# Context quad in four pieces, matmuls on ones, shared roots, z in other PSUM banks

## The edit

The first context quad is loaded, cast and split in four pieces instead of two, and the first product waits piece by piece. The constants come in one load, behind the key weights; context rows and x rows come on the other queue, before the value weights. Fourteen matmuls on ones run before the first product. VectorE now computes var + eps, the negated means and the group's scale and shift; GpSimd keeps the power -1/2 (and one multiply). The low parts of the feed-forward weight are interleaved with the roots. Four of the z products (batches 2 to 5) move to the banks of g and f, and some units of the second quad change places.

```diff
-PZ_ORDER = (("z", range(4)), ("p", range(4)), ("x", range(4)), ...
-            ("z", range(4, 8)), ("x", range(4, 8)), ("l", range(4, 8)))
+PZ_ORDER = (("z", (0, 1)), ("p", range(4)), ("x", range(4)), ...
+            ("z", (6, 7)), ("x", range(4, 8)), ("l", range(4, 8)))
+GF_ORDER = (("z", (2, 3)), ("g", range(4)), ("f", range(4)), ("g", range(4, 8)), ("z", (4, 5)), ("f", range(4, 8)))
+CTX_PARTS = [(0, slice(k, k + 1)) for k in range(KC)] + [(1, slice(k, k + 2)) for k in range(0, KC, 2)]
...
 # SyncE
-                context_in(0, 0)
-                context_in(0, 1)
+                for u in range(KC):
+                    context_in(u)
+                rows_in(cs, ctx, 0, c_in)
+                rows_in(xs, x, 0, x_in)
                 for u in range(K_UNITS, KV_UNITS):
                     sp.dma_start(chunk(kv_raw, u, KV_UNIT), chunk(w_kv, u, KV_UNIT)).then_inc(kv_in[u], 16)
-                rows_in(xs, x, 0, x_in)
+                rows_in(cs, ctx, 1, c_in)
                 rows_in(xs, x, 1, x_in)
...
 # GpSimd
                 def ln_root(i, ready, done):
                     pool.wait_ge(ready, i + 1)
-                    s.done(nc.gpsimd.tensor_scalar(var_eps[:, at], mv[:, at, 1], EPS, None, ALU.add))
-                    s.done(nc.gpsimd.tensor_scalar(shift[:, at], mv[:, at, 0], -1.0, None, ALU.mult))
-                    s.settle()
                     s.done(nc.gpsimd.tensor_tensor(rstd[:, at], var_eps[:, at], minus_half[:, 0:2], ALU.pow))
                     s.settle()
                     nc.gpsimd.tensor_tensor(shift[:, at], shift[:, at], rstd[:, at], ALU.mult).then_inc(done, 1)
...
-                group_affine(0)
-                dense_low()
+                group_root(0)
+                dense_low(0, 2)
                 ln_root(0, ln1_mv, ln1_rstd)
+                dense_low(2, 3)
                 ln_root(1, ln1_mv, ln1_rstd)
+                dense_low(3, 4)
...
 # ScalarE
-                act.dma_start(consts_sb[:, 0:2 * P], consts[:, 0:2 * P]).then_inc(wz_in, 16)
                 for u in range(1, K_UNITS):
                     act.dma_start(chunk(kv_raw, u, KV_UNIT), chunk(w_kv, u, KV_UNIT)).then_inc(kv_in[u], 16)
...
-                act.dma_start(consts_sb[:, 2 * P:6 * P + 2], consts[:, 2 * P:6 * P + 2]).then_inc(const_in, 16)
+                act.dma_start(consts_sb[:], consts).then_inc(const_in, 16)
+                high(kv_split, kv_in, kv_raw, kv_hi, 0, 1, KV_UNIT)
+                context_high(0, KC)
+                high(kv_split, kv_in, kv_raw, kv_hi, 1, K_UNITS, KV_UNIT)
                 act.wait_ge(wzt_mm, 1)
                 nc.scalar.copy(wzt_sb[:], bank(GN_BANK, P)).then_inc(wzt_out, 1)
-                high(kv_split, kv_in, kv_raw, kv_hi, 0, 1, KV_UNIT)
-                context_high(0)
-                high(kv_split, kv_in, kv_raw, kv_hi, 1, KV_UNITS, KV_UNIT)
-                projected(0, 1)
+                projected(0, 2)
+                normalise(0, ln0_rstd, ln0_done)
                 z_copy(0, 2)
-                normalise(0, ln0_rstd, ln0_done)
-                projected(1, 2)
+                high(kv_split, kv_in, kv_raw, kv_hi, K_UNITS, KV_UNITS, KV_UNIT)
...
 # TensorE
+                def keep_running(count):
+                    pe.wait_ge(step, 1)
+                    for n in range(count):
+                        nc.tensor.matmul(bank(GN_BANK, P), k_ones[:], k_ones[:], start=True, stop=True)
...
+                keep_running(14)
+                project(0, 1)
                 context_weights()
-                project(0, 2)
+                project(1, 2)
                 z(0, 2)
                 project(2, 3)
                 z(2, QUAD)
...
-                project(CTX_END[0] + 6, CTX_END[1])
                 for b in (4, 5):
                     p_product(b)
                     g_product(b)
                 turn("l", 0)
                 turn("l", 1)
+                project(CTX_END[0] + 6, CTX_END[1])
                 for b in (6, 7):
                     p_product(b)
                     g_product(b)
                 turn("l", 2)
                 turn("l", 3)
-                z(QUAD, B)
+                z(QUAD, QUAD + 2)
                 project(CTX_END[1], CTX_END[1] + 1)
+                z(QUAD + 2, B)
+                project(CTX_END[1] + 1, CTX_END[1] + 2)
                 group_sums(1)
-                project(CTX_END[1] + 1, CTX_END[1] + 2)
+                project(CTX_END[1] + 2, CTX_END[1] + 3)
                 deviation_sums(1)
```

More of the change, by code:

```diff
@@ L54 @@
 CTX_END, KV_END, Q_END, N_PROJ = [ENDS[0], ENDS[1]], [ENDS[2], ENDS[4]], [ENDS[3], ENDS[5]], len(PROJ)
-PZ_ORDER = (("z", range(4)), ("p", range(4)), ("x", range(4)), ("p", (4, 5)), ("l", (0, 1)), ("p", (6, 7)), ("l", (2, 3)),
-            ("z", range(4, 8)), ("x", range(4, 8)), ("l", range(4, 8)))
+PZ_ORDER = (("z", (0, 1)), ("p", range(4)), ("x", range(4)), ("p", (4, 5)), ("l", (0, 1)), ("p", (6, 7)), ("l", (2, 3)),
+            ("z", (6, 7)), ("x", range(4, 8)), ("l", range(4, 8)))
 PZ_USES = [(kind, b) for kind, batches in PZ_ORDER for b in batches]
-GF_USES = [(kind, b) for i in range(QUADS) for kind in "gf" for b in range(i * QUAD, i * QUAD + QUAD)]
+GF_ORDER = (("z", (2, 3)), ("g", range(4)), ("f", range(4)), ("g", range(4, 8)), ("z", (4, 5)), ("f", range(4, 8)))
+GF_USES = [(kind, b) for kind, batches in GF_ORDER for b in batches]
+CTX_PARTS = [(0, slice(k, k + 1)) for k in range(KC)] + [(1, slice(k, k + 2)) for k in range(0, KC, 2)]
 TURNED = [use for use in PZ_USES if use[0] in "xl"]
@@ L74, in gf_bank, with z_bank, products @@
     return GF_BANK[GF_USES.index((kind, b)) % 2]
+def z_bank(b):
+    return gf_bank("z", b) if ("z", b) in GF_USES else pz_bank("z", b)
 def spilled(u):
     return 16 * sum(1 if PROJ[n][0] == "V" else 2 for n in range(u % SLOTS, u + 1, SLOTS))
-def products(nc, out, pairs):
+def products(nc, out, pairs, ready=None):
     last = None
@@ L86, in products @@
     for i, ((lh, ll), (rh, rl)) in enumerate(pairs):
+        if ready:
+            ready(i)
         nc.tensor.matmul(out, lh, rh, start=(i == 0), stop=False)
@@ L185, in sems @@
             return [sem(n) for n in names.split()]
-        key_first, wz_in, const_in, ffn_in, fbias_in, kernel_in, bias_in = sems("key_first wz_in const_in ffn_in fbias_in kernel_in bias_in")
+        key_first, const_in, ffn_in, fbias_in, kernel_in, bias_in = sems(
+            "key_first const_in ffn_in fbias_in kernel_in bias_in")
         o_in = [sem(f"o_in{u}") for u in range(O_UNITS)]
         x_in, c_in = ([sem(f"{n}{i}") for i in range(B // 2)] for n in ("x_in", "c_in"))
-        ctx_in = [sem(f"ctx_in{i}") for i in range(2 * QUADS)]
+        ctx_in = [sem(f"ctx_in{u}") for u in range(len(CTX_PARTS))]
         kv_in, q_in = [sem(f"kv_in{u}") for u in range(KV_UNITS)], [sem(f"q_in{u}") for u in range(Q_UNITS)]
@@ L261, in rows_in, with context_in @@
                         .then_inc(arrived[i], 16)
-                def context_in(i, half):
-                    at = slice(2 * half, 2 * half + 2)
-                    sp.dma_start(hid_raw[i][:, at], ctx_quads[i, :, at]).then_inc(ctx_in[2 * i + half], 16)
+                def context_in(u):
+                    i, at = CTX_PARTS[u]
+                    sp.dma_start(hid_raw[i][:, at], ctx_quads[i, :, at]).then_inc(ctx_in[u], 16)
                 def query_weights(first, last):
@@ L440, in _ @@
                 s.done(nc.gpsimd.memset(magic[:, 1:2], -MAGIC))
+                s.settle()
                 def ln_root(i, ready, done):
@@ L494, in dense_scaled, with dense_low @@
                             .then_inc(ffn_scaled, 1)
-                def dense_low():
-                    pool.wait_ge(ffn_scaled, KC)
-                    for k in range(KC):
+                def dense_low(first, last):
+                    for k in range(first, last):
                         pool.wait_ge(ffn_high, k + 1)
@@ L540, in _ @@
                 ln_root(0, ln0_mv, ln0_rstd)
+                low(kv_split, kv_raw, kv_hi, kv_lo, K_UNITS, K_UNITS + 1, KV_UNIT)
                 ln_root(1, ln0_mv, ln0_rstd)
-                low(kv_split, kv_raw, kv_hi, kv_lo, K_UNITS, KV_UNITS, KV_UNIT)
+                low(kv_split, kv_raw, kv_hi, kv_lo, K_UNITS + 1, KV_UNITS, KV_UNIT)
                 sums(0, 4)
                 dense_scaled()
-                group_affine(0)
-                dense_low()
+                group_root(0)
+                dense_low(0, 2)
                 ln_root(0, ln1_mv, ln1_rstd)
+                dense_low(2, 3)
                 ln_root(1, ln1_mv, ln1_rstd)
+                dense_low(3, 4)
                 biases(0, 2)
@@ L558, in _ @@
                 low(q_split, q_raw, q_hi, q_lo, 2, 5)
-                group_affine(1)
+                group_root(1)
                 ln_root(2, ln1_mv, ln1_rstd)
@@ L592, in high, with context_high @@
                         nc.scalar.copy(chunk(dst, u, unit), chunk(raw, u, unit)).then_inc(split[HI], 1)
[L594 to L597, removed]
```

(136 more changed lines are left out.)

37 lines of the change are left out of this document (12 added, 25 removed).

## The program it belongs to

```python
# block 1, n = layernorm(x), ctx = context (8, 128, 512), 8 groups of 16 rows
t = Wt @ ctx;  p = Wp @ n;  g = Wg @ ctx             # 128x128 weights, per batch
att = sum(p * g, over a group)                        # one number per group
y = blockdiag(Wz) @ (att * t)                         # = att * (blockdiag(Wz) @ Wt) @ ctx
x = x + (y - mean) * rsqrt(var + eps) * gn_w + gn_b + ctx   # mean, var over a group
# block 2
x = x + layernorm(x) @ w.T + bias                     # w = weight_q * scales, 512x512
# block 3, hidden = concat(ctx, layernorm(x))
q = lat @ Wq.T;  k = hidden @ Wk.T;  v = hidden @ Wv.T      # 16 query heads, 4 key heads of 96
x = x + softmax(q k / sqrt(96)) v @ Wo.T
# block 4: 8-bit quantised dense layer and its residual
```

## Where the time went without the edit

| | |
|---|---|
| median of 3 runs | 430.05 us (429.28 to 431.65) |
| profiled execution, its own time | 429.95 us |
| its span | 428.2 us |
| TensorE busy | 388.3 us (91%) |
| VectorE, ScalarE, GpSimd busy | 263.9, 205.6, 181.2 us |
| TensorE busy in 0 to 12.8 us | 0.80 us |
| TensorE busy in 39 to 54 us | 12.35 of 15 us |
| TensorE busy in 80 to 100 us | 15.12 of 20 us |

### One profiled run, no edit

How to read it: one execution, slowest core, us unless ns; L and a number is a source line. 1 busy time by engine, 2 the same in 40 slices (tenths; PEclk the granted TensorE clock), 3 DMA queues, 4 the chain that set the end, 5 groups by cost and what they waited for, 6 DMA issues and landing times.

```text
span 428.2 us, 6178 instructions
## 1 busy us (share of the span) xinstructions
PE 388.3 (91%) x2070; PEld 318.1 (74%) x2070; DVE 263.9 (62%) x508; ACT 205.6 (48%) x510; POOL 181.2 (42%) x187
## 2 busy tenths in 40 slices
PE   0899799888899999999998899999999999999941
PEld 0668598457788887888887788888788888888830
DVE  1565854556534447633367458768687778858875
ACT  3366173553422334244567566656655566556111
POOL 0684973844911100048234324343646465454310
PEclk9999989999999999999999999999999999999975
DMA  7999841405254699799984848393837649320201
GB/s 280 395 319 332 298 132 73 171 0 142 95 175 131 193 339 378 258 256 321 357 259 121 188 133 196 93 230 94 195 89 205 167 152 230 92 61 20 78 26 49
DMA packets 43120, 78.41 MB, mean 183 GB/s; under 512 B 4304, under 2 KB 29008, under 8 KB 41424
## 3 DMA queue, kind: packets, MB, share of 16 engines
q1 hardware_dynamic: 41824, 75.78, 58.5%
q10 hardware_dynamic: 1264, 2.23, 1.5%
HBM read 45.48 MB, written 29.36 MB: 175 GB/s over the span
## 4 chain that ended last, share of the span: by engine, by line
PE 76%; DVE 8%; DMA 4%; ACT 4%; POOL 4%; issue 2%; SPq 1%; ACTq 0%; DVEq 0%; POOLq 0%
PE psum L87 14%; PE psum L88 14%; PE psum L89 14%; PE psum L1453 5%; PE psum L1480 4%; PE psum L1482 4%; PE psum L1481 4%; DMA q_t<-q_scratch 3%; PE psum L1369 2%; PE psum L1368 2%; PE psum L1367 2%; PE psum L1319 2%; DMA consts_sb<-in_consts 2%; PE psum L1332 2%; POOL ffn_lo L501 1%
## 5 line engine op out<-in xcount | busy, mean ns | idle before, releaser
L506 POOL TENSOR_TENSOR probs<-probs,small_all 128x1024 f32<-128x1024 f32 x32 | 60.6, 1894 | 83.1 <-DVE small_all L1041 83.1
L687 ACT ACTIVATE probs<-psum,small_all 128x256 f32<-128x256 f32 x128 | 59.2, 484 | 3.2 <-DVE small_all L1034 3.2
L696 ACT CAST p_t<-psum 128x512 fp32r<-128x512 f32 x64 | 34.4, 591 | 38.8 <-PE psum L1453 38.7
L1053 DVE TENSOR_TENSOR o_t<-psum,o_t 96x512 fp32r<-96x512 f32 x32 | 22.0, 686 | 41.9 <-ACT o_t L703 41.7
L963 DVE SCALAR_TENSOR_TENSOR stage<-psum,stage 128x512 fp32r<-128x512 f32 x24 | 16.6, 691 | 42.9 <-ACT stage L656 42.9
L1034 DVE TENSOR_REDUCE small_all<-psum 128x4 f32<-128x1024 f32 x32 | 38.8, 1214 | 3.9 <-PE psum L89 3.2
L1046 DVE TENSOR_TENSOR p_t<-psum,p_t 128x512 fp32r<-128x512 f32 x64 | 40.9, 679 | 0.0
L87 PE MATMUL psum<-hid_hi,q_hi 128*128 128x512 f32 x96 | 38.0, 396 | 1.7 <-DVE stage_v L956 1.7
L87 PE MATMUL psum<-k_t,q_t 96*128 96x256 f32 x128 | 37.6, 294 | 1.3 <-DMA q_t<-q_scratch 1.3
L656 ACT ACTIVATE stage<-psum 128x512 fp32r<-128x512 f32 x24 | 14.4, 598 | 50.3 <-PE psum L89 48.1
L89 PE MATMUL psum<-hid_hi,q_lo 128*128 128x512 f32 x96 | 37.5, 390 | 0.0
(11 more groups left out here) (174 smaller groups left out, 992.8 us busy)
## 6 DMA issues: line engine op xcount, KB each, us to landing
q_t<-q_scratch SPq DMA_DIRECT2D x8, 1536.0 KB, 12.1
q_scratch<-stage SPq DMA_DIRECT2D x24, 384.0 KB, 6.5
v_scratch<-stage_v SPq DMA_DIRECT2D x16, 384.0 KB, 3.2
k_t<-k_scratch SPq DMA_DIRECT2D x8, 768.0 KB, 6.1
val<-v_scratch SPq DMA_DIRECT2D x8, 768.0 KB, 4.5
k_scratch<-stage SPq DMA_DIRECT2D x12, 384.0 KB, 3.0
q_raw<-in_w_q SPq DMA_DIRECT2D x6, 512.0 KB, 8.2
q_scratch<-stage SPq DMA_DIRECT2D x24, 128.0 KB, 6.8
```

Source lines behind the costliest of these rows:

```text
L506: nc.gpsimd.tensor_tensor(probs[j % 3][:], probs[j % 3][:], rinv[j % 2][:].unsqueeze(2).to_broadcast([P, G, 2 * P]), ALU.mult)\
L687: ins = nc.scalar.activation(probs[j % 3][:, h, :], scores(j)[:, h, :], ACT.Exp, bias=neg_max[j % 2][:, h:h + 1], accum_out=rsum[j % 2][:, ...
L696: nc.scalar.copy(p_t[j % 2][:, HI, c, :], bank(PT_BANK[c])).then_inc(pt_hi, 1)
```

## A guess before measuring

TensorE, busy 388.3 of 428.2 us, was taken to bound the kernel. Gains of 5.5 (start), 4 (middle) and 3 us (second quad) sum to 12.5, from 430.05 to about 417.5 us; range 413 to 424 with 8 in 10.

## Measured

Faster: a run takes 1.6% less time than it did.

The changed kernel takes 423.38 us (median of 4, 421.42 to 423.92) against 429.66 us before; the ratio, which is that of the executions and not of the two medians, is 0.9836, with a 95% interval of 0.9801 to 0.9871. It is faster by 1.6%, about half of what was forecast. Executions of one and the same kernel differ here by up to some 5 us (13 later ones of the kernel before took 428.64 to 433.38 us), so differences of a microsecond are read from traces, at fixed points of TensorE's work.

The account below looks back on a forecast made before the run.

Parts of the forecast that it names:

- the middle: First normalised rows, behind GpSimd's feed-forward low parts: TensorE's 2.6 us wait and about 1.4 us of slow matmuls go; 4 us.
- the second quad: Second context quad: a projection unit fills a 1.6 us wait, z in four banks drops 1.1 us; 3 us with smaller neighbours.
- Start: Kernel's head: first product near 8.3 us instead of 12.8, some 2 us of slow matmuls saved, 1 taken back; 5.5 us.
- late value weights: At project(3): the value weights' low parts, now cast after z_copy on ScalarE, take back 1 us.
- a stall taken off TensorE before the attention should arrive at the end: Whole kernel: TensorE holds 76% of the chain, so time saved before the attention should shorten the total.
- The warning of the prediction: Where TensorE overtakes the query weights' low parts, part of the gain more likely returns as new waits; no size given.

## Looking back

### Why the prediction was right in direction and too large in size

The kernel became faster because TensorE reaches the attention 10.15 us earlier (first scores at 189.34 us against 199.49): 5.4 us are won by the first group sums and 4.7 us behind the first feed-forward product. It ends only 6 us earlier because 4.1 us are lost again at one place in the attention, the load of the queries of batch 2. Of the forecast lead of 12.5 us, 6.5 are missing: the middle gave 3.9 us less and the attention took 4.1, while the second quad gave 1.7 more. That 423.38 us still lies in the stated range of 413 to 424 owes something to this offset.

- *Start: first product near 8.3 us, 2 us more from the full clock, less 1 us for late value weights; 5.5 us in all.* The sum held: the lead is 5.40 us at the first group sums. Its parts came out otherwise, and that two misses cancelled is luck. The first product starts at 7.67 us and steps at full pace, but the fourth context piece took 7.48 us to land, and the first unit waited for it; the wait for the value weights did not appear, nor any stand of TensorE for the x rows. With the start alone put into the kernel before, TensorE was 5.06 us ahead at the first product and still 3.65 us at the scores, and the kernel took 426.25 us against 432.11.
- *Middle: the 2.6 us wait for the first normalised rows goes, and 1.4 us of slow matmuls behind it; 4 us.* This step failed. That wait went, but the stretch from the first group sums to the first feed-forward product brought 0.06 us (lead 5.40 to 5.46). What it won was spent on new stands: 1.8 us before the deviation sums, with a granted clock of 0.62 behind it, and 0.8 us before the first feed-forward product. The edits there were still worth something: with the start alone in the kernel before, the lead shrank over the same stretch from 5.01 to 3.73 us. The prediction counted a wait as gained when its chain was shortened, without asking how busy the next engine in line was. VectorE is busy for 15.0 of the 16.5 us from 36.5 to 53 us, and GpSimd's work beside it slows it: a low part of 1024 columns took 2.30 us instead of 1.22 and an operation on four columns 1.19 us instead of 0.16, each some 1.0 to 1.1 us more, a little less than one GpSimd operation (1.26 to 1.28 us). With the loads of keys and queries issued one head earlier the changed kernel took 419.30 us; with GpSimd's scaling of the feed-forward weight left out as well, these operations came back to 1.22 and 0.16 us, TensorE's new stand before the deviation sums went, and the time fell to 417.44 us. That is 1.9 of the missing 3.9 us; the rest is of the size of the two stands on VectorE that were left there, 0.53 and 1.44 us. With VectorE's two low parts put later instead, that same stand and its low clock went too, but new stands of 0.70, 1.73 and 1.42 us on VectorE took it back (419.60 us).
  The Trainium skill, page "SBUF — State Buffer", section "Who interferes with whom", states that a VectorE instruction with two SBUF inputs contends with a GpSimd instruction that reads SBUF, and calls the ports that they share an exclusive lock. The trace agrees: with the scaling left out, two operations on four columns took 1.26 and 1.22 us beside GpSimd's low parts of 1.30 and 1.29 us.
- *Second quad: waits of 1.6 and 1.1 us and smaller neighbours go; 3 us.* The waits went as said, and the size was too small: the lead grew by 4.7 us, from 5.46 at the first feed-forward product to 10.15 at the scores. TensorE's listed stands between 80 and 120 us fell from 6.5 us (1.65, 1.05, 0.71, 1.47, 1.11, 0.55) to 2.55 us (0.80, 1.75). Which of the edits removed which stand is not shown by a run of its own.
- *No term for the attention; "a stall taken off TensorE before the attention should arrive at the end".* This is the second step that failed. TensorE stood 2.58 us for the queries of batch 2 (1.34 us before), and behind the longer stand it worked for some 6 us at a granted clock of 0.50; together 4.1 us. With that load issued one head earlier the changed kernel took 419.30 us and kept the lead to the end (10.46 us). With eight matmuls on ones ahead of the wait and the load where it was, the clock stayed at 1.00 and the kernel took 420.60 us; but in that execution the queries landed 1.7 us sooner after their issue (11.6 us against 13.3). The warning of the prediction, that part of the gain may return as new waits, named the query weights' low parts; it returned as waits for VectorE in the middle and for the load of the queries themselves.

What stays open: why the queries took 13.3 us to land in that execution of the changed kernel and about 12.1 us before. The loads are issued at the same point of TensorE's work in both, so that the change made them late is not shown. In the kernel before with early loads, other small transfers came late there in its profiled execution (2.64 us). The stretch has little room, and only one execution of each kernel was traced. How much it costs seems to vary: the changed kernel's executions of 423.92 (the traced one) and 423.86 us had a mean granted clock of 0.973, those of 422.89 and 421.42 us one of 0.981, so the low clock behind the queries may be missing in the latter two. The 4.1 us are those of the traced execution; what the others lost there is not known.

### What to carry to other kernels

A lead won at the head of a kernel has to be followed through every later point where TensorE meets a transfer, at the same piece of work in both traces; the totals alone hide where it is lost. Before a wait is counted as gained, look at the busy share of the engine that ends it: where VectorE is full, shortening one chain brings the next wait, and work on GpSimd beside it lengthens VectorE's two-input operations. Matmuls on ones ahead of real work paid at the start here, where the first real matmuls then stepped at 0.23 to 0.24 us instead of 0.43; that they save the clock in a long stand in mid-kernel is not shown.

### What the runs showed of the hardware that was not expected

- The price of a stand of TensorE is not proportional to its length. Stands of 1.07, 1.34 and, at 103 us, 1.74 to 1.75 us left the granted clock at 1.00; stands of 1.77 us (at 36.5 us), 2.58 and 2.64 us were followed by stretches at 0.62, 0.50 and 0.60. Length alone does not decide: with early loads the stand at 36.5 us was 1.75 us, as long as the one at 103 us, and 0.57 followed it. The Trainium skill, page "TensorE: Matmul & The Clock Gate", section "HAM oscillation — how this bites in real kernels", tells of a wait for data behind which a matmul kernel starts again at the throttled clock. The stretch at 0.50 behind the 2.58 us is of this kind, though the wait in the page's example is longer.
- An operation of VectorE on four columns can cost 1.2 us instead of 0.16 while GpSimd runs beside it, over seven times its own length. A low part of 1024 columns lost about the same microsecond, so small operations on a critical chain are hit hardest. The cost goes both ways: two of GpSimd's four scaling operations beside VectorE's low parts took 2.29 and 2.27 us, the other two 1.28 and 1.26.
